# The token mix of a gated feed-forward layer: scaled weights and two accumulating matmuls in place of three vector passes

## The edit

The weights of r and k are transposed as before, and ScalarE now scales each of them twice on its way to w_T: once by mu and once by 1 - mu, which VectorE computes into before_share at the start. For each piece TensorE multiplies the tokens in h_T by the first and the same tokens shifted by one by the second, and adds both in the same PSUM bank. The three VectorE passes of mix_for and their buffers are gone. The waits for the mixes become a wait for the copy to h_T, and the places of the second layer's work in the last group move forward by one to three.

```diff
--- before.py
+++ after.py
@@ -136,7 +136,9 @@
         minus_half = sb("minus_half", [P, TC], F32)
         neg_mean_rstd = sb("neg_mean_rstd", [P, B * NT], F32)
         w_sb = sb("w_sb", [P, 3, C], F32)
-        w_T = sb("w_T", [P, 3, C], F32)
+
+        w_T = sb("w_T", [P, 5, C], F32)
+        before_share = sb("before_share", [P, 2], F32)
         h_T = sb("h_T", [P, B, 1 + T], F32)
         gate = sb("gate", [P, B * NT, C], F32)
         o_sb = sb("o_sb", [P, B * NT, C], F32)
@@ -144,10 +146,6 @@
         z_sb = qk_rest[:, 0:B, :].rearrange("p b (t c) -> p (b t) c", c=C)
         k_act = qk_rest[:, B:2 * B, :].rearrange("p b t -> p (b t)")
 
-
-        parts_memory = qk_parts[:, :, :, :].rearrange("p i a t -> p (i a t)").bitcast(F32)
-        change = parts_memory[:, 0:B * T]
-        mixed = parts_memory[:, B * T:3 * B * T].rearrange("p (i t) -> p i t", i=2)
 
         ring_ps = psum("ring_ps", [P, RING + 1, BANK], F32)
         max_ps = psum("max_ps", [P, 2, 2, BANK], F32)
@@ -212,8 +210,7 @@
         h_ready = sem("h_ready")
         h_turned = sem("h_turned")
         h_copied = sem("h_copied")
-        k_mixed = sem("k_mixed")
-        r_mixed = sem("r_mixed")
+        shares_taken = sem("shares_taken")
         k_ready = sem("k_ready")
         r_ready = sem("r_ready")
         k_act_done = sem("k_act_done")
@@ -467,21 +464,26 @@
             def mix_k(p):
 
 
-                pe.wait_ge(k_mixed, p + 1)
+                pe.wait_ge(h_copied, p + 1)
+                if p == 0:
+
+                    pe.wait_ge(tail_set, 2)
                 if 0 < p < 3:
 
                     pe.wait_ge(gated, p)
-                first = PIECES[p][0] * P
-                nc.tensor.matmul(mix_bank(p, 1), w_T[:, 1, :], mixed[:, 1, first:first + PIECES[p][1] * P],
-                                 start=True, stop=True).then_inc(k_ready, 1)
+                b, token, count = PIECES[p][0] // NT, PIECES[p][0] % NT * P, PIECES[p][1] * P
+                nc.tensor.matmul(mix_bank(p, 1), w_T[:, 1, :], h_T[:, b, 1 + token:1 + token + count], start=True, stop=False)
+                nc.tensor.matmul(mix_bank(p, 1), w_T[:, 3, :], h_T[:, b, token:token + count], start=False, stop=True)\
+                    .then_inc(k_ready, 1)
 
             def mix_r(p, pair):
 
-                pe.wait_ge(r_mixed, p + 1)
                 for t in (2 * pair, 2 * pair + 1):
-                    token = (PIECES[p][0] + t) * P
-                    mm = nc.tensor.matmul(mix_bank(p, 0)[:, t * C:(t + 1) * C], mixed[:, 0, token:token + P], w_T[:, 0, :],
-                                          start=True, stop=True)
+                    b, token = PIECES[p][0] // NT, (PIECES[p][0] % NT + t) * P
+                    nc.tensor.matmul(mix_bank(p, 0)[:, t * C:(t + 1) * C], h_T[:, b, 1 + token:1 + token + P], w_T[:, 0, :],
+                                     start=True, stop=False)
+                    mm = nc.tensor.matmul(mix_bank(p, 0)[:, t * C:(t + 1) * C], h_T[:, b, token:token + P], w_T[:, 2, :],
+                                          start=False, stop=True)
                 mm.then_inc(r_ready, 1)
 
             def mix_out(p, pair):
@@ -490,7 +492,7 @@
                 for t in (2 * pair, 2 * pair + 1):
                     token = (PIECES[p][0] + t) * P
                     mm = nc.tensor.matmul(mix_bank(p, 1)[:, t * C:(t + 1) * C], k_act[:, token:token + P],
-                                          w_T[:, 2, :], start=True, stop=True)
+                                          w_T[:, 4, :], start=True, stop=True)
                 mm.then_inc(v_ready, 1)
 
             def beside_last_group(place):
@@ -501,33 +503,33 @@
                     turn_attention(place - 1)
                 elif place == 12:
                     turn_h(0)
-                elif place == 16:
+                elif place == 15:
                     mix_k(0)
-                elif place in (17, 18):
-                    mix_r(0, place - 17)
-                elif place in (20, 21):
-                    mix_out(0, place - 20)
-
-                elif place in (22, 23):
-                    turn_attention(8 + place - 22)
+                elif place in (16, 17):
+                    mix_r(0, place - 16)
+                elif place in (19, 20):
+                    mix_out(0, place - 19)
+
+                elif place in (21, 22):
+                    turn_attention(8 + place - 21)
                 elif place == 24:
                     turn_h(1)
                 elif place in (25, 26):
                     turn_attention(10 + place - 25)
-                elif place == 29:
+                elif place == 27:
                     mix_k(1)
-                elif place in (30, 31):
-                    mix_r(1, place - 30)
-                elif place in (34, 35):
-                    mix_out(1, place - 34)
-                elif place == 37:
+                elif place in (28, 29):
+                    mix_r(1, place - 28)
+                elif place in (31, 32):
+                    mix_out(1, place - 31)
+                elif place == 36:
                     turn_h(2)
-                elif place == 41:
+                elif place == 39:
                     mix_k(2)
-                elif place in (42, 43):
-                    mix_r(2, place - 42)
-                elif place in (46, 47):
-                    mix_out(2, place - 46)
+                elif place in (40, 41):
+                    mix_r(2, place - 40)
+                elif place in (43, 44):
+                    mix_out(2, place - 43)
 
                 elif place in (51, 52):
                     turn_attention(12 + place - 51, range(GPB - 1))
@@ -585,7 +587,7 @@
 
             pe.wait_ge(first_parts, ROW1 + 2)
             pe.wait_ge(rests_taken, ROW1 + 2)
-            pe.wait_ge(w_scaled, 2)
+            pe.wait_ge(w_scaled, 5)
             pe.wait_ge(first_half_landed, 2 * PARTS * 16)
 
             for e in range(UNITS * LEAD):
@@ -654,9 +656,13 @@
             second_part(0, which, 4, half_of(half))
 
             act.wait_ge(w_turned, 1)
-            nc.scalar.activation(w_T[:, 0:2, :].rearrange("p i c -> p (i c)"), max_ps[:, 1, 1, 0:2 * P], ACT.Identity)\
-                .then_inc(w_scaled, 1)
-            nc.scalar.activation(w_T[:, 2, :], max_ps[:, 1, 1, 2 * P:3 * P], ACT.Identity, scale=0.5).then_inc(w_scaled, 1)
+            act.wait_ge(columns_landed[1], 2 * 16)
+            act.wait_ge(shares_taken, 1)
+            for i in range(2):
+                turned = max_ps[:, 1, 1, i * P:(i + 1) * P]
+                nc.scalar.activation(w_T[:, i, :], turned, ACT.Identity, scale=columns[:, 2 + i:3 + i]).then_inc(w_scaled, 1)
+                nc.scalar.activation(w_T[:, 2 + i, :], turned, ACT.Identity, scale=before_share[:, i:i + 1]).then_inc(w_scaled, 1)
+            nc.scalar.activation(w_T[:, 4, :], max_ps[:, 1, 1, 2 * P:3 * P], ACT.Identity, scale=0.5).then_inc(w_scaled, 1)
             second_part(1, 1, ROW1 + 1)
             second_part(1, 0, ROW1 + 2)
 
@@ -694,11 +700,11 @@
                     take_gate(0)
                 elif place == 25:
                     copy_h(1)
-                elif place == 32:
+                elif place == 31:
                     take_gate(1)
-                elif place == 38:
+                elif place == 37:
                     copy_h(2)
-                elif place == 45:
+                elif place == 43:
                     take_gate(2)
 
             def group(n, first=False, last=False):
@@ -748,6 +754,7 @@
             nc.vector.memset(k_stack[P // 2:P, 0, :, :], 1.0).then_inc(ones_set, 1)
             dve.wait_ge(columns_landed[0], 2 * 16)
             dve.wait_ge(columns_landed[1], 2 * 16)
+            nc.vector.tensor_scalar(before_share[:, :], columns[:, 2:4], -1.0, 1.0, ALU.mult, ALU.add).then_inc(shares_taken, 1)
 
             def take_rest(b, which, counted, tokens=slice(0, T)):
 
@@ -863,20 +870,6 @@
                     nc.vector.tensor_scalar(h_sb[:, t, :], y_sb[:, t, :], mean_var[:, 0, t, 0:1],
                                             rstd[:, 0, t:t + 1], ALU.subtract, ALU.mult).then_inc(h_ready, 1)
 
-            def mix_for(p, i):
-
-                b, token, first, count = PIECES[p][0] // NT, PIECES[p][0] % NT * P, PIECES[p][0] * P, PIECES[p][1] * P
-                before, now = h_T[:, b, token:token + count], h_T[:, b, 1 + token:1 + token + count]
-                if i == 1:
-                    dve.wait_ge(h_copied, p + 1)
-                    if p == 0:
-
-                        dve.wait_ge(tail_set, 2)
-                    link(nc.vector.tensor_tensor(change[:, first:first + count], now, before, ALU.subtract))
-                nc.vector.scalar_tensor_tensor(out=mixed[:, i, first:first + count], in0=change[:, first:first + count],
-                                               scalar=columns[:, 2 + i:3 + i], in1=before, op0=ALU.mult, op1=ALU.add)\
-                    .then_inc((r_mixed, k_mixed)[i], 1)
-
             def square_k(p):
 
```

(10 more changed lines are left out.)

## The program it belongs to

```python
# first layer
q = x * rotation; k = x * entangle; v = x          # per head and channel
out = softmax(q @ k.T / sqrt(8)) @ v
h = layernorm(x + out)
# second layer, for h of shape (B, T, C)
x_prev = concatenate([zeros((B, 1, C)), h[:, :-1, :]], axis=1)
xr = mu_r * h + (1.0 - mu_r) * x_prev
xk = mu_k * h + (1.0 - mu_k) * x_prev
r = sigmoid(einsum('btc,dc->btd', xr, W_r))
k = einsum('btc,dc->btd', xk, W_k)
out = r * einsum('btc,dc->btd', square(relu(k)), W_v)
return layernorm(h + out)
```

## Where the time went without the edit

| | before |
|---|---|
| time, median of 3 runs | 449.22 us (448.12 to 449.87) |
| span of the profiled execution | 447.4 us |
| TensorE matmul (PE) busy | 406.0 us, 91% |
| VectorE (DVE) busy | 356.7 us, 80% |
| ScalarE (ACT) busy | 298.5 us, 67% |
| GpSimd (POOL) busy | 50.6 us, 11% |
| chain that ended last, by engine | PE 83%, DVE 7%, issue 3% |

### Its profile

One profiled execution on the slowest core, in us unless ns is written; L12 is line 12 of the kernel. 1 busy time (PEld: TensorE's weight loads), 2 busy tenths in 40 slices (PEclk: granted clock), 3 DMA queues, 4 the chain that ended last, 5 costly groups with the idle time before them and its releaser, 6 DMA issues.

```text
span 447.4 us, 7379 instructions
## 1 busy us (share of the span) xinstructions
PE 406.0 (91%) x2197; PEld 130.3 (29%) x2237; DVE 356.7 (80%) x420; ACT 298.5 (67%) x584; POOL 50.6 (11%) x106
## 2 busy tenths in 40 slices
PE   4088999999999999999969999999999999999854
PEld 3011222222222232322212222222222232445423
DVE  5399888888888888888856888888888888797766
ACT  5400577777777777777747777777777777666671
POOL 9900010001000100000000100010001000012321
PEclk9999999999999999999998999999999999999986
DMA  5536300021002100110012000300000000000020
GB/s 147 149 91 216 98 11 3 0 72 37 3 0 67 42 2 1 54 55 1 1 48 66 1 2 3 105 3 0 3 0 3 1 1 2 0 3 1 1 70 25
DMA packets 10997, 15.57 MB, mean 35 GB/s; under 512 B 2448, under 2 KB 8464, under 8 KB 10384
## 3 DMA queue, kind: packets, MB, share of 16 engines
q1 hardware_dynamic: 10960, 15.08, 11.4%
HBM read 10.68 MB, written 4.19 MB: 33 GB/s over the span
## 4 chain that ended last, share of the span: by engine, by line
PE 83%; DVE 7%; issue 3%; DMA 2%; ACT 2%; SPq 2%; POOL 0%; POOLq 0%; ACTq 0%; DVEq 0%
PE ring_ps L432 27%; PE ring_ps L421 25%; PE max_ps L403 25%; DVE neg_max L789 2%; PE max_ps L451 1%; ACT probs L718 1%; DMA q_stack<-q_parts 1%; DMA columns<-in_L_ffn_mu_k_dram 1%; PE max_ps L475 1%; PE max_ps L483 1%; PE ring_ps L411 1%; DMA q_stack<-max_turned 1%; SPq L281 0%; PE ring_ps L475 0%; DVE qk_parts L876 0%
## 5 line engine op out<-in xcount | busy, mean ns | idle before, releaser
L789 DVE TENSOR_REDUCE neg_max<-max_ps 128x1 f32<-128x1024 f32 x256 | 301.6, 1219 | 69.2 <-PE max_ps L403 69.2
L718 ACT ACTIVATE probs<-ring_ps 128x512 f32<-128x512 f32 x512 | 267.9, 604 | 89.1 <-PE ring_ps L421 79.7
L403 PE MATMUL max_ps<-k_stack,q_stack 125*128 125x512 bf16 x512 | 163.6, 403 | 15.5 <-DMA q_stack<-q_parts 11.9
L421 PE MATMUL ring_ps<-q_stack,k_stack 128*128 128x512 bf16 x472 | 148.1, 384 | 6.9 <-issue 4.8
L432 PE MATMUL ring_ps<-probs,v_aug 128*32 128x512 f32 x1024 | 137.0, 607 | 0.1
L421 PEld LDWEIGHTS ring_ps<-q_stack,k_stack 128*128 128x128 bf16 x512 | 40.3, 97 | 149.9 <-ACT probs L718 124.9
L403 PEld LDWEIGHTS max_ps<-k_stack,q_stack 125*128 125x128 bf16 x512 | 49.1, 100 | 71.4 <-DVE neg_max L789 21.1
L1013 POOL TENSOR_TENSOR max_parts<-neg_max,no_max 128x16 bf16<-128x16 f32 x16 | 3.5, 220 | 345.1 <-DVE neg_max L789 345.1
L432 PEld LDWEIGHTS ring_ps<-probs,v_aug 128*32 128x32 f32 x1024 | 20.2, 108 | 52.5 <-ACT probs L718 45.2
L664 ACT ACTIVATE max_turned<-ring_ps 48x128 bf16<-48x128 bf16 x16 | 4.3, 270 | 37.2 <-PE ring_ps L411 37.2
L1055 POOL TENSOR_TENSOR rstd<-var_eps,minus_half 128x4 f32<-128x4 f32 (+1 forms) x10 | 9.0, 899 | 37.3 <-DVE var_eps L846 37.3
(11 more groups left out here) (72 smaller groups left out, 123.5 us busy)
## 6 DMA issues: line engine op xcount, KB each, us to landing
k_stack<-k_parts SPq DMA_DIRECT2D x24, 192.0 KB
q_stack<-q_parts SPq DMA_DIRECT2D x48, 96.0 KB
q_parts<-qk_parts SPq DMA_DIRECT2D x10, 128.0 KB, 3.4
k_parts<-qk_parts SPq DMA_DIRECT2D x5, 256.0 KB, 3.2
x_sb<-in_L_attn_inputs_dram SPq DMA_DIRECT2D x4, 256.0 KB, 3.6
out_dram<-o_sb SPq DMA_DIRECT2D x3, 256.0 KB, 2.2
q_stack<-max_turned SPq DMA_DIRECT2D x16, 12.0 KB
out_dram<-o_sb SPq DMA_DIRECT2D x2, 128.0 KB, 1.8
```

What stands on the lines that cost most here:

```text
L403: mm = nc.tensor.matmul(max_ps[:, e % 2, half, :], q_stack[0:MAX_ROW, buf, tile // HS2, h, tile % HS2 * P:(tile % HS2 + 1) * P], k_stack[0 ...
L421: nc.tensor.matmul(ring_ps[:, slot(fill_rank(0, u, last)), :], k_stack[:, j % BUF, h, tile * P:(tile + 1) * P], q_stack[:, j % BUF, half, ...
L718: nc.scalar.activation(probs[:, s % 2, h, :], ring_ps[:, slot(fill_rank(0, u, last)), :], ACT.Exp, scale=SCALE).then_inc(ring_drained, 1)
L789: nc.vector.tensor_reduce(neg_max[:, tile // (NT // 2), column:column + 1], max_ps[:, e % 2, :, :].rearrange("p k t -> p (k t)"), AX.X, AL ...
```

## Expected

The prediction took TensorE as the limit in the last group of heads, with VectorE's mix passes beside it. It summed 449.2 + 3.4 (woven part) + 0.9 (tail) = 453.5 us, range 451.3 to 455.6.

## Measured

The kernel now needs 1.1% more time.

The kernel with the change takes 454.06 us (median of 5 runs, 451.42 to 455.04) against 449.22 us before (median of 5 runs, 446.64 to 449.87): ratio 1.0107, with a 95% interval of 1.0067 to 1.0148. It is slower by 4.8 us by the medians.

What follows compares the result with a forecast made beforehand.

Steps and rivals of the forecast that it cites:

- TensorE is the limit where the pieces are woven in: Last group of heads: TensorE is busy 4.00 us of 5 in the two emptiest stretches read, at full clock.
- The added passes cost 5.4 us: Last group of heads: three more key matmuls (2.7 us) and twelve more gate matmuls (2.7 us) on TensorE.
- 2.0 us of idle time come back: Before the token mixes in the last group: 1.0 us idle in each of two stretches, 2.0 us won back.
- two 5 us stretches: The two emptiest stretches read in the last group, both right before a token mix, each with 1.0 us idle.
- The woven part: Second-layer work between score and weighing matmuls in the last group: net about +3.4 us.
- The tail grows by 0.9 us at the low clock: Pieces 3 and 4, TensorE's granted clock 0.52: doubled matmuls queue, adding about 0.9 us if the clock rises as before.
- the gain of the first piece: Tail: its key matmul starts 0.78 us earlier without the VectorE passes.
- the cost of a further k matmul: Tail: a second key matmul of 256 tokens takes 1.04 us more per piece at the low clock.
- The scalings at the start count as nothing: Start of the kernel: the three further scalings lie beside transfers and add no time.

## Looking back

### Why the prediction was right

The prediction was 453.5 us, slower; 454.06 us was measured, against 449.22 us before. The cause of the slowdown is the second TensorE matmul of each pair in pieces 0 to 2, which the last attention group can't hide. With these matmuls issued twice in the kernel before, and all else unchanged, the time rose from 448.25 to 453.43 us; with them left out of the kernel after, the stretch of the last attention group that holds pieces 0 to 2 fell from 41.39 to 36.44 us and the time came within its uncertainty of the kernel before (ratio 1.0021, 0.9984 to 1.0059).

Point by point:

- **TensorE is the limit where the pieces are woven in.** Right. TensorE was busy 34.42 of 36.88 us there (about 35 us, since the trace lacks five of its matmuls), and 39.91 of 41.39 us after.
- **The added passes cost 5.4 us, three k matmuls of 0.9 us and twelve r matmuls of 0.22 us.** Right in mechanism and size. The trace of after shows 0.86 and 0.22 us from start to start, so 5.2 us, and the doubling alone lengthened the stretch by 5.16 us.
- **2.0 us of idle time come back, because TensorE no longer waits for VectorE's mixes.** Near for the passes alone, and in part by luck. Taking them out gave 1.83 us at the old places (42.04 to 40.21 us). But the prediction summed all idle time of two 5 us stretches, and only 0.45 and 0.85 us of it were waits for a mix (L464 is a transpose of h, L475 the k matmul):

```profile
395.75 0.66 PE L464 MATMUL max_ps<-ident,h_sb 128*128 128x128 f32 x4 [0.55 <-DVE h_sb L863]
...
398.61 1.12 PE L475 MATMUL max_ps<-qk_parts,w_T 128*128 128x512 f32 x2 [0.45 <-DVE qk_parts L876]
...
418.11 1.12 PE L475 MATMUL max_ps<-qk_parts,w_T 128*128 128x512 f32 x2 [0.85 <-DVE qk_parts L876]
```

  The 0.55 us ahead of the transposes waited for the normalised tokens, and they are still there after the change (0.56 us); the last 0.15 us is a score matmul without a record. What made up for it is that a wait costs more from start to start than its idle time: two score matmuls need 0.43 us, and here the k matmul behind them started 1.06 and 1.45 us after the first of them, so 0.63 and 1.02 us were lost, 1.65 us in all. The term was mis-sized as a net one as well, since the prediction passed over the new places, which took 1.18 us back (40.21 to 41.39 us). The woven part therefore cost 4.5 us and not 3.4.
- **The tail grows by 0.9 us at the low clock.** Too high. It was 0.1 us shorter in the profiled run, where the low clock lasted about 3.4 us instead of 6.8, and 0.1 to 0.6 us longer in three traces of kernels with the same tail, where it lasted long. The two parts are larger than their sum: without the second matmuls the tail took 15.81 us, so VectorE's passes had been worth 1.17 us, and the second matmuls then cost 1.1 to 1.8 us. The prediction took 0.78 us as the gain of the first piece; its k matmul started 1.0 us earlier, counted from the last weighing, in each of the five traces without the passes. It took 1.04 us as the cost of a further k matmul; from start to start one holds the engine for 0.86 us at the low clock.
- **The scalings at the start count as nothing.** Not contradicted: the attention reached its second row-maxima copy 0.30 us later, but that time moved by 1.4 us among five traces with the same work at the start.

So the mechanism was right, and the total came so close partly by luck: 1.1 us too little in the woven part, 0.3 to 1.0 us too much in the tail.

Where VectorE's saving went is shown too. VectorE lost 6.1 us of work in the woven stretch (29.00 to 22.93 us busy), and with single matmuls this made the stretch just 0.44 us shorter at the new places (36.88 to 36.44 us). The passes had run beside TensorE, and what reached it of them was worth about 1.8 us.

The traces account for the 1.18 us that the new places cost, but only one part was tried by a run. Moved forward, the transposes of two token tiles meet ScalarE's copy of the attention sums while it is being made (0.46 us lost), a score matmul near the end of the group waits for ScalarE's exponentials (0.48 us), and two more float32 matmuls stand right behind a weighing, where each takes 0.10 us longer (0.2 us). These are read from the traces. With the transposes alone put back, 0.21 us returned; the other two weren't tried by themselves.

### What to carry to other kernels

Moving arithmetic from VectorE into a second accumulating matmul pays only where TensorE has idle time; price it by the start-to-start distance of one such matmul (at the full clock 0.22 us for 128 float32 columns, 0.86 us for 512) times their number, and set against it only the waits that reach TensorE, not VectorE's busy time. If the places in a woven schedule are moved together with the arithmetic, time the two apart: here the move took back 1.18 of 1.83 us. When two profiled runs differ by less than the medians do, cut both traces at common events before reading a cause out of the difference. And before reading idle time, compare the counts of matmuls and weight loads: five missing records made 0.5 us of idle time here that wasn't there.

### What the runs showed of the hardware

The start of the second pass of the loop over the groups held a pause of TensorE that no wait explains. It varied from trace to trace, from 2.00 to 3.86 us, and in three of seven traces about 3.4 us at the low clock followed. The two together give the distance between two row-maxima copies, 22.72 us elsewhere:

| kernel | pause, us | clock behind it | distance less 22.72, us |
|---|---|---|---|
| after, with single matmuls in the tail | 2.04 | full | 2.10 |
| after | 2.54 | full | 2.61 |
| before, with the woven matmuls doubled | 3.52 | full | 3.59 |
| after, with single woven matmuls | 3.60 | full | 3.67 |
| after, at the places of before | 2.00 | low | 3.68 |
| before | 3.51 | low | 5.22 |
| after, with the transposes put back | 3.86 | low | 5.61 |

With the full clock the distance grew by the pause, within 0.1 us, and with the low one by the pause and 1.7 us. The length of the pause didn't decide it: the clock fell behind the shortest one, 2.00 us, and stayed full behind 3.60 us. In the last kernel of the table the low clock is visible as 1.03 us for a pair of matmuls that takes 0.60 us (L418 is a score matmul, L400 one for the row maxima):

```profile
234.34 1.03 PE L418 MATMUL ring_ps<-q_stack,k_stack 128*128 128x512 bf16 x2 [3.86 <-issue]
235.17 1.06 PE L400 MATMUL max_ps<-k_stack,q_stack 125*128 125x512 bf16 x2
```

By its range of 3.5 us (24.82 to 28.33 us) the distance is nearly as large an effect as the change. It probably separates runs of one kernel too (446.64 to 449.87 us for the kernel before in its five runs), but each kernel has only one trace, so this isn't shown. What fills the pause was not tried.

The low-clock stretch in the tail was the second surprise. With the same 3.74 us of idle time it lasted about 3.4 us in one trace and 6.8 us in the six others. It began 0.5 to 2.7 us before the end of that idle time in those six, and 0.5 us behind it in the one. The tail of one arithmetic moved between 16.87 and 17.56 us with it.
